# Turned probabilities behind the key matmuls, key weights on Pool, earlier loads, and a second batch spread by TensorE

**Profile.** One profiled execution on the slowest core, in us unless ns is written; L12 is line 12 of the kernel. 1 busy time (PEld: TensorE's weight loads), 2 busy tenths in 40 slices (PEclk: granted clock), 3 DMA queues, 4 the chain that ended last, 5 costly groups with the idle time before them and its releaser, 6 DMA issues.

```text
span 404.6 us, 14909 instructions
## 1 busy us (share of the span) xinstructions
PE 370.2 (92%) x5706; PEld 281.0 (69%) x5706; DVE 319.0 (79%) x447; ACT 279.9 (69%) x593; POOL 191.6 (47%) x232
## 2 busy tenths in 40 slices
PE   4958989999999999999999998999999999998875
PEld 3526626787878778687877787878777687776652
DVE  1565677989889888989888989889899988986611
ACT  2523544887787878778786887877777778776651
POOL 5533533554546453555555555545444554532221
PEclk9968999999999999999999999999999999999998
DMA  7583552355565655555554654545555555333321
GB/s 245 205 322 109 154 162 73 87 159 160 165 178 164 184 165 177 167 171 178 165 175 144 189 151 153 169 150 165 178 163 168 169 166 182 93 109 111 94 79 52
DMA packets 38216, 63.19 MB, mean 156 GB/s; under 512 B 8332, under 2 KB 17130, under 8 KB 37898
## 3 DMA queue, kind: packets, MB, share of 16 engines
q1 hardware_dynamic: 24474, 28.01, 25.6%
q10 hardware_dynamic: 13680, 34.30, 24.7%
HBM read 28.61 MB, written 8.50 MB: 92 GB/s over the span
## 4 chain that ended last, share of the span: by engine, by line
PE 61%; issue 12%; DMA 10%; POOL 8%; DVE 4%; ACT 3%; ACTq 1%; POOLq 0%; SPq 0%; DVEq 0%
PE ps_k L380 11%; PE ps_k L436 10%; DMA bc<-rows_dram 8%; PE ps L368 8%; PE ps_g L394 5%; PE ps_g L416 5%; PE ps_f L352 5%; PE ps_h L336 4%; PE ps_g L402 4%; PE ps_h L331 3%; POOL su L705 3%; PE ps_g L426 2%; POOL wu L731 2%; PE ps_g L357 2%; POOL wd L722 1%
## 5 line engine op out<-in xcount | busy, mean ns | idle before, releaser
L722 POOL TENSOR_TENSOR wd<-dpj,bc 128x128 f32<-128x128 f32 x32 | 14.6, 458 | 117.4 <-DMA bc<-rows_dram 110.2
L855 DVE SCALAR_TENSOR_TENSOR wk<-w3s,pa,bc 128x256 f32<-128x256 f32 x64 | 64.8, 1051 | 2.4 <-DMA bc<-rows_dram 2.4
L436 PE MATMUL ps_k<-su,wo 128*128 128x256 f32 x256 | 64.0, 392 | 1.2 <-ACT su L610 1.2
L380 PE MATMUL ps_k<-wk,x 128*128 128x256 f32 x256 | 62.6, 389 | 0.0
L368 PE MATMUL ps<-x,w 128*128 128x256 f32 x256 | 61.1, 382 | 1.0 <-DVE x L863 0.9
L699 POOL TENSOR_TENSOR x<-x,yc 128x512 f32<-128x512 f32 x32 | 40.8, 1274 | 38.3 <-DVE yc L869 38.3
L436 PEld LDWEIGHTS ps_k<-su,wo 128*128 128x128 f32 x256 | 45.9, 189 | 16.9 <-issue 10.7
L380 PEld LDWEIGHTS ps_k<-wk,x 128*128 128x128 f32 x256 | 47.2, 195 | 6.4 <-issue 1.0
L368 PEld LDWEIGHTS ps<-x,w 128*128 128x128 f32 x256 | 46.8, 192 | 7.0 <-ACT w L564 1.3
L590 ACT ACTIVATE y<-ps,cols,pa 128x256 f32<-128x256 f32 x64 | 32.7, 561 | 26.5 <-PE ps L368 26.3
L705 POOL TENSOR_TENSOR su<-su,sinv 128x512 f32<-128x512 f32 x32 | 33.7, 1052 | 27.6 <-DVE sinv L910 27.5
(11 more groups left out here) (94 smaller groups left out, 726.4 us busy)
## 6 DMA issues: line engine op xcount, KB each, us to landing
bc<-rows_dram ACTq DMA_DIRECT2D x30, 448.0 KB, 4.8
bk<-ct SPq DMA_DIRECT2D x128, 64.0 KB, 2.4
vx<-vt SPq DMA_DIRECT2D x128, 64.0 KB, 1.9
bv<-vx SPq DMA_DIRECT2D x128, 64.0 KB, 2.0
outT<-su ACTq DMA_DIRECT2D x32, 256.0 KB, 2.3
xin<-xT ACTq DMA_DIRECT2D x30, 256.0 KB, 3.7
su<-wdec ACTq DMA_DIRECT2D x1, 1935.0 KB, 9.0
su<-wdec ACTq DMA_DIRECT2D x1, 1920.0 KB, 9.9
```

Of the source, the lines that this page charges most:

```text
L380: mm = pe.matmul(ps_k[:, a * D:(a + 1) * D], x2[:, slot, c * S + a * P:c * S + (a + 1) * P], wk[:, par, c, :], start=(c == 0), stop=(c == ...
L436: mm = pe.matmul(ps_o[:, o * S:(o + 1) * S], wo[:, par, c, o * P:(o + 1) * P], ot[:, c * S:(c + 1) * S], start=(c == 0), stop=(c == C - 1) ...
L855: ins = dve.scalar_tensor_tensor(out=wk[:, par, c, :], in0=wks[:, c, :], scalar=pa[:, PA_STYLEK + c:PA_STYLEK + c + 1], in1=bc[:, par, R_D ...
```

**Starting point.**

| | before |
|---|---|
| median of 3 runs (lowest, highest) | 404.87 us (402.84, 406.77) |
| profiled execution, its time / its span | 406.49 us / 404.6 us |
| busy: PE, PEld, DVE, ACT, POOL | 92%, 69%, 79%, 69%, 47% |
| chain that ended last, by engine | PE 61%, issue 12%, DMA 10%, POOL 8%, DVE 4%, ACT 3% |
| PE busy in 20:40, 40:60, 100:220, 220:340 us | 13.50, 17.59, 116.52, 116.26 us |
| granted TensorE clock in the same stretches | 0.74, 1.00, 1.00, 1.00 |

**Computes.**

```python
dg, db = cond @ down_gamma, cond @ down_beta          # L0: down, relu, up
ug, ub = cond @ up_gamma, cond @ up_beta
x = x + (relu(x @ (down_project * dg + db)) @ (up_project * ug + ub) + x)

s1 = cond @ (affine_w / sqrt(128)).T + affine_b       # L1: modulated linear, clamp
d1 = rsqrt(sum((weight * s1) ** 2) + 1e-08)
x = x + clip(((x * s1) @ weight.T) * d1 + bias, -256, 256)

wk = k_w * sk; wk = wk * rsqrt(sum(wk ** 2) + 1e-08)  # L2: q = k = v = x @ wk.T + k_b
kx = (x @ wk.T + k_b).reshape(256, 16, 16)            # 16 heads; per token, heads attend to heads
A = softmax(einsum('nhd,njd->nhj', kx, kx) / 4)
x = x + (modulated_linear(A @ kx, so, o_w) + o_b)

U = (cond @ W_dec + b_dec).reshape(257, 30)           # L3: low rank
x = x + (x @ (U[:-1] @ V) + U[-1] @ V)
```

**Modification.** In a step, TensorE turns the probabilities behind the key matmuls in place of ahead of them, and ScalarE spreads the turned probabilities at the head of the next step. ScalarE issues the loads of `x` and of the row before y (the L1 activation), and the store after it. From batch 4 on, Pool makes `wk`, in two whole products between the down scaling and the up scaling, where VectorE made it in two fused operations. Batch 1's row is spread by TensorE and copied by ScalarE, as batch 0's was, and the key demodulations of batches 0 and 1 are spread by TensorE and read from PSUM; so the first broadcast loads are those of batches 2 and 3, issued by SP. TensorE's wait for the last decoder row moves from step 0 to step 2. The declarations of semaphores and their numbers are left out.

```diff
@@ -226,11 +227,14 @@
             sp.dma_start(xin[:, 1, :], xT[1].rearrange("p c s -> p (c s)")).then_inc(x_in[1], 16)
 
             sp.wait_ge(su_act, SA_ROWS)
+            sp.dma_start(rows_dram[:, 0:R_DK], rows[:, 0:R_DK]).then_inc(rows_out, 16)
             sp.wait_ge(su_dve, SU_ROWS)
-            sp.dma_start(rows_dram, rows[:, :]).then_inc(rows_out, 16)
-            sp.wait_ge(rows_out, 16)
-            sp.dma_start(bc[:, 0, R_DK:], rows_dram[0:1, R_DK:].to_broadcast([P, D])).then_inc(bc_in[0], 16)
-            sp.dma_start(bc[:, 1, :], rows_dram[1:2, :].to_broadcast([P, NROW])).then_inc(bc_in[1], 16)
+            sp.dma_start(rows_dram[:, R_DK:], rows[:, R_DK:]).then_inc(rows_out, 16)
+            sp.wait_ge(rows_out, 32)
+            for b in (2, 3):
+                after(sp, wd_ready, b - 2)
+                after(sp, wu_ready, b - 2)
+                sp.dma_start(bc[:, b - 2, :], rows_dram[b:b + 1, :].to_broadcast([P, NROW])).then_inc(bc_in[b - 2], 16)
...
@@ -274,7 +278,7 @@
-            first = cond[:, 0:1].to_broadcast([CD, P])
+            first, second = (cond[:, b:b + 1].to_broadcast([CD, P]) for b in range(2))
...
+
+            def second_scales():
+                pe.wait_ge(su_act, SA_ROWS)
+                pe.matmul(ps_g[:, 2, 0:2 * HID], second, gbd, start=True, stop=True)
+                pe.matmul(ps_l, second, gbu, start=True, stop=True).then_inc(su_pe, 1)
+
+            def first_key_demodulations():
+                pe.wait_ge(su_dve, SU_ROWS)
+                for b in range(2):
+                    mm = pe.matmul(ps_g[:, 0, b * D:(b + 1) * D], idn[0:B, b:b + 1].to_broadcast([B, P]), rows[:, R_DK:R_DK + D],
+                                   start=True, stop=True)
+                mm.then_inc(su_pe, 1)
...
@@ -449,8 +465,12 @@
                     scores(i + 1, (j + 1) % 2)
                 if has(i + 3):
                     key(i + 3, (j + 3) % UNROLL, (j + 1) % 2)
+                if i == -4:
+                    second_scales()
                 l1(i + 4)
                 if i == -4:
+                    first_key_demodulations()
+                    pe.wait_ge(bc1_ready, 2)
                     variances(ps_l, 2, x2[:, 1, :])
...
             def step(i, j):
                 if i == B:
                     out_proj(i - 1, (j + 1) % 2)
-                if i == 0:
+                if i == 2:
                     pe.wait_ge(su_dve, SU_LAST)
...
@@ -481,10 +501,10 @@
                     turn(i)
                 if has(i + 4):
                     l1(i + 4)
-                if has(i + 1):
-                    turn_probs(i + 1)
                 if has(i + 3):
                     key(i + 3, (j + 3) % UNROLL, (j + 1) % 2)
+                if has(i + 1):
+                    turn_probs(i + 1)
...
             def loads(b, par):
                 if has(b) and (not isinstance(b, int) or b >= 2):
                     load_x(b, par)
-                    load_bc(b, par)
+                    if isinstance(b, int) and b == 4:
+                        act.wait_ge(rows_out, 32)
+                    if not isinstance(b, int) or b >= 4:
+                        load_bc(b, par)
...
@@ -634,6 +657,9 @@
                 make_w1(i + 4)
                 if i == -4:
                     root(0, SU_VAR1)
+                    act.wait_ge(su_pe, SP_BC1)
+                    act.copy(bc[:, 1, 0:2 * HID], ps_g[:, 2, 0:2 * HID]).then_inc(bc1_ready, 1)
+                    act.copy(bc[:, 1, R_UG:R_UG + 2 * D], ps_l).then_inc(bc1_ready, 1)
                     put_demodulation()
...
@@ -645,13 +671,13 @@
                     act.dma_start(wds[:, P * K:], wdec[:, P * K:]).then_inc(ld_wdec[1], 16)
                     root(1, SU_VARO)
                 loads(i + 6, j % 2)
-                if has(i + 1):
-                    take_probs(i + 1)
 
             def step(i, j):
                 if isinstance(i, int) and i < 0:
                     fill(i, j)
                     return
+                if has(i):
+                    take_probs(i)
                 if isinstance(i, int) and i == B:
                     z(i - 1, (j + 1) % 2)
                 if has(i + 4):
@@ -672,13 +698,11 @@
                     z(i - 1, (j + 1) % 2)
                 if has(i):
                     take_turned(i)
+                loads(i + 6, j % 2)
...
                     y(i + 4)
-                if has(i + 1):
-                    take_probs(i + 1)
                 if has(i - 2):
                     store(i - 2, j % 2)
-                loads(i + 6, j % 2)
...
+            def make_wk(b, par):
+                after(pool, pa_ready, b)
+                after(pool, wk_ready, b - 1)
+                after(pool, key_done, b - 2)
+                pool.wait_ge(bc_in[par], pair_count(b - 2, par))
+                pool.tensor_tensor(wk[:, par, :, :], wks[:, :, :], bc[:, par, R_DK:R_DK + D].unsqueeze(1).to_broadcast([P, C, D]),
+                                   ALU.mult).then_inc(wk_half, 1)
+                after(pool, wk_half, b - 4)
+                pool.tensor_tensor(wk[:, par, :, :], wk[:, par, :, :], pa[:, PA_STYLEK:PA_STYLEK + C].unsqueeze(2).to_broadcast([P, C, D]),
+                                   ALU.mult).then_inc(wk_ready, 1)
...
             def scale_down(b, par):
-                if not isinstance(b, int) or b > 0:
-                    pool.wait_ge(bc_in[par], pair_count(b, par))
+                if isinstance(b, int) and b == 1:
+                    pool.wait_ge(bc1_ready, 1)
+                elif not isinstance(b, int) or b > 1:
+                    pool.wait_ge(bc_in[par], pair_count(b - 2, par))
...
             def scale_up(b, par):
                 row = bc[:, par, :]
+                if isinstance(b, int) and b == 1:
+                    pool.wait_ge(bc1_ready, 2)
...
@@ -745,6 +784,9 @@
                     return
                 if has(i + 5):
                     scale_down(i + 5, (j + 1) % 2)
+                if has(i + 4):
+                    make_wk(i + 4, j % 2)
+                if has(i + 5):
                     scale_up(i + 5, (j + 1) % 2)
...
             def make_wk(b, par):
-
                 after(dve, pa_ready, b)
                 after(dve, key_done, b - 2)
-                dve.wait_ge(bc_in[par], pair_count(b, par))
+                if b < 2:
+                    dve.wait_ge(su_pe, SP_DK)
+                    demod = ps_g[:, 0, b * D:(b + 1) * D]
+                else:
+                    dve.wait_ge(bc_in[par], pair_count(b - 2, par))
+                    demod = bc[:, par, R_DK:R_DK + D]
                 for c in range(C):
                     ins = dve.scalar_tensor_tensor(out=wk[:, par, c, :], in0=wks[:, c, :], scalar=pa[:, PA_STYLEK + c:PA_STYLEK + c + 1],
-                                                   in1=bc[:, par, R_DK:R_DK + D], op0=ALU.mult, op1=ALU.mult)
+                                                   in1=demod, op0=ALU.mult, op1=ALU.mult)
                 ins.then_inc(wk_ready, 1)
...
@@ -973,7 +1020,6 @@
                 if has(i - 2):
                     make_out(i - 2, j % 2)
                 if has(i + 4):
-                    make_wk(i + 4, j % 2)
                     clip(i + 4)
```

More of the change, by code:

```diff
@@ L137, in build @@
         ld_gamma, ld_wdec = sem("ld_gamma"), [sem("ld_wdec0"), sem("ld_wdec1")]
-        bc0_ready = sem("bc0_ready")
+        bc0_ready, bc1_ready = sem("bc0_ready"), sem("bc1_ready")
         rows_out = sem("rows_out")
@@ L148, in build @@
         pa_ready, pb_ready, w1_ready, wo_ready = sem("pa_ready"), sem("pb_ready"), sem("w1_ready"), sem("wo_ready")
-        wd_half, wu_half = sem("wd_half"), sem("wu_half")
+        wd_half, wu_half, wk_half = sem("wd_half"), sem("wu_half"), sem("wk_half")
         wd_ready, wu_ready, wk_ready = sem("wd_ready"), sem("wu_ready"), sem("wk_ready")
@@ L187, in build @@
         SA_SQK, SA_SQ, SA_ROOTK, SA_ROWS, SA_STY, SA_PA0, SA_ROOT1, SA_ROOTO = 1, 2, 3, 4, 5, 6, 7, 8
-        SP_STY, SP_BC0, SP_VARK, SP_ROWS, SP_VAR1, SP_VARO, SP_LAST = 1, 2, 3, 4, 5, 6, 7
+        SP_STY, SP_BC0, SP_VARK, SP_ROWS, SP_VAR1, SP_BC1, SP_DK, SP_VARO, SP_LAST = 1, 2, 3, 4, 5, 6, 7, 8, 9
         FIRST, LAST = 8, 26
@@ L483, in step @@
                     l1(i + 4)
+                if has(i + 3):
+                    key(i + 3, (j + 3) % UNROLL, (j + 1) % 2)
                 if has(i + 1):
                     turn_probs(i + 1)
-                if has(i + 3):
-                    key(i + 3, (j + 3) % UNROLL, (j + 1) % 2)
             for i in range(-4, 0):
```

**After the run.** Run time went up by 1.1%.

The changed kernel took 410.4 us (median of 20 runs) beside 405.3 us for the kernel before: 1.011 times as long, 95% interval 1.009 to 1.014. The ratio is of fast runs alone (those within 1.5% of the fastest run of their kernel, medians 409.5 and 405.0 us), the two medians before it are of all 20. The profiled execution took 411.7 us (span 409.9), 0.3% above that median, so its trace stands for it.

What follows compares the result with a forecast made beforehand. TensorE was taken as nearly full in steady steps, with a ring of broadcast, Pool, transposes and spread behind it; 404.9 - 6 (steady steps) - 5 (fill) = 394 us, range 386 to 401.

Steps and rivals of the forecast that it cites:

- The ring opens: Steady steps: late broadcast delays Pool, TensorE's transposes, ScalarE's spread, then the next broadcast; load lands some 2 us earlier.
- Pool can carry the key weights: Steady steps: two more 128x512 products add 2.1 us a batch to Pool and fit into what it idles.
- The spread fits at the head of the step: Next step's head: two spread instructions of 0.69 us, just about covered by the down and scores matmuls.
- The fill gains 5 us: Fill: broadcasts of 4.45 and 5.43 us on the chain, one replaced, one issued early; half of 9.9 us counted.
- about 6 us over 32: Steady steps: most of TensorE's 5.3 us matmul waits at the transposes per 23 batches comes back.
- The strongest way to the other side: Pool still late, spread delays attention and relu 0.4 us a step, 13 us against 5 won; over 1% slower: 0.07.

**Why the prediction was wrong.**

The forecast was 394 us (386 to 401), faster: 6 us from the steady steps and 5 us from the fill. Measured were 410.4 us, 1.1% slower.

**The ring opens: right in the main.** The prediction said that a late broadcast makes Pool late, Pool makes TensorE's transposes wait, and that the change breaks this. TensorE's waits for Pool at the transposes went from 5.6 us to none, Pool's wait for the broadcast from 79.0 to 13.8 us (100 to 340 us). With the spread moved to the head of the next step alone, the old order of TensorE kept, the kernel took 399.7 us (0.985 of before), and TensorE's waits for Pool there were 0.2 us. Pool itself still waited 74.1 us for the broadcast in that kernel, so what ended TensorE's wait was not an earlier landing.

**Pool can carry the key weights: right.** Predicted 2.1 us a batch; the two products took 1.28 and 1.04 us, 2.3 us in all, and TensorE waits for Pool nowhere. With them back on VectorE, behind x1 (the sum that ends L0) and not at their old place ahead of the clamp, and the loads left early, the kernel took 408.9 us with 16.1 us of waits for code, as many as the changed kernel's 16.2 us.

**The spread fits at the head of the step: right.** The move alone gained 1.5%.

**The fill gains 5 us: right.** The first key matmul of batch 4 came 4.7 us earlier; with the changed fill alone the kernel took 400.4 us, 0.989 of before.

**The step that failed** is the gain of "about 6 us over 32" batches in the steady steps. It counted what waits for the broadcast ("the load is issued before y, so it lands some 2 us earlier") and put at nothing, without a reason, what the moved transfers and work make wait: TensorE's own instructions. Between the first key matmuls of batches 4 and 31 the kernel lost 9.5 us in place of gaining. The broadcast did land earlier, by 3.1 us, and the waits that the 6 us were made of did go. But the 16 KB packets with TensorE's next 256 instructions start 1.46 us into the step (median) where they started at 0.32 us. Scores and attention use up instructions fastest, 128 in about 1 us each, so it is in the attention matmuls that TensorE stands without code: 16.2 us in 12 stops, against 1.8 us before. Each stop begins at an instruction count whole multiples of 256 apart from the others and ends 1.2 to 1.6 us after such a packet. That is the main cause of the measured outcome: 14.4 us of new waits for code, against 6.8 us of old waits at the transposes (for Pool and for ScalarE's copy) that went in the same stretch.

**What makes the code late** is shown in part. x (256 KB) and the broadcast (448 KB) now cross the DMA engines from 2.7 us ahead of a step's start to 1.4 us into it, and the store (256 KB), which went ahead of them before, lands behind them at 2.4 us. With the broadcast cut from 448 to 64 KB and nothing else in the program changed (the up scales and key demodulations of later batches are then left out), the waits fell to 10.7 us and the time to 400.4 us; with the loads issued 1.2 to 1.5 us further ahead, to 9.1 us and 402.2 us. Both runs left every other part of the change in place. So the early loads' traffic costs some 8 to 10 us in the changed kernel; 9 to 11 us of waits stay.

The loads' early place is not bad as such. With the loads alone put back, behind y and the store, the kernel took 430.2 us and the waits for code were 21.6 us: the loads were then issued 1.63 and 1.01 us ahead of the step, and the packets came 2.39 us into it, after x had landed (1.51 us). In the kernel before the loads were issued 0.94 and 0.34 us ahead, and the packet got in ahead of most of their bytes: ScalarE's queue took 6% of the engines from 3 to 1 us before the packet started, against 82% after. The moves in the steady step add up in this: x is issued 1.38 us ahead of the step when the spread is moved, 1.63 us when the key weights leave VectorE as well, and 3.64 us when the loads go ahead of y.

**The rival that is left** is the key weights' old place. With the loads back and VectorE making the key weights ahead of the clamp, as before, the kernel took 402.1 us with 9.6 us of waits for code; with the key weights alone moved on from there, to Pool, 430.2 us, and to VectorE behind x1, 429.3 us. In this last kernel the loads were issued 1.01 and 0.36 us ahead of the step, nearly as in the kernel before, and yet the packets started at 2.06 us and the waits were 21.1 us. So the loads' place does not by itself decide when the code comes. Why the key weights' place matters so much is not shown, and no run keeps them at their old place with the loads early.

**The strongest way to the other side** was put at 413 us, by Pool delivering late and the spread holding up the attention. The time came within 3 us of it by luck, for the mechanism was another: TensorE waited for neither.

Two more things stay open. The fill gains 1.1% alone, and so do the transposes behind the keys with the spread at the head, but with loads back and the key weights at their old place the two took 402.1 us, some 5 us more than the parts would give, with 9.6 us of waits for code; the eight matmuls that the fill adds shift the block borders by 16 instructions, and no run isolates that. And no trace shows when a block is asked for, only when its packet starts: that the packet waits behind load traffic, and is not also asked for later, rests on the thin broadcast and on the loads further ahead. Seven of the kernels share the changed program of TensorE, and with it the borders of the blocks. For three blocks TensorE begins the block ahead of them within 0.3 us of the step's start in all seven, and yet their packets start 1.0 to 1.2 us into the step with the thin broadcast, 1.3 to 1.7 us in the changed kernel and 2.4 to 2.9 us with the loads back; with the loads further ahead they start at 1.5 to 2.0 us, no earlier than in the changed kernel, so that run's gain comes from other blocks.

**What to carry to other kernels.**

A transfer that is moved earlier is priced by what it meets as well as by what waits for it; list what else uses the DMA engines in the stretch into which it moves, the engines' own code included. In a kernel with a long unrolled stream, "issue" waits in the middle of a run of small matmuls, at counts 256 instructions apart, were late code here: look for the instruction queue's packets around them. Time the parts of a change alone and together: here two parts gave 1.1% each and the whole was slower than none.

**What the hardware showed that was not expected.**

TensorE stood without instructions for 0.8 to 2.6 us at a time (up to 2.9 us with the loads put back and the key weights behind x1), in a kernel whose instruction queue has 0.8% of the DMA engines' time, and a data load cut from 448 to 64 KB took a third of these waits away. The Trainium skill, page "Runtime: NRT & Kernel Launch", section "Instruction fetch mechanics", says that an engine's code is refilled in 16 KiB blocks of 256 instructions through a DMA queue of the sequencer's own, at a cost that is mostly hidden. The trace agrees on the block (46 packets of 16,384 bytes, stops whole multiples of 256 apart) and not on the cost, 16.2 us of 409.9 here. The Trainium skill, page "DMA: Bandwidth & Descriptors", section "Issuing engines are not separate DMA queues", says that DMAs started by ScalarE, SyncE or GpSimd run on the same 16 engines and interleave. It does not speak of instruction packets; the traces here suggest that these are held up by the same traffic, as the packet's start moved from 1.46 to 0.75 us into the step when ScalarE's broadcast was made thin.

Long stops of TensorE also cost clock, though not each of them. In the kernel after, the granted clock fell from 1 to 0.5 (1.2 in place of 2.4 GHz) behind the stops of 2.60 and 1.65 us at 243 and 268 us, and did not behind one of 1.64 us at 189 us; with the loads put back alone it fell six times between 60 and 375 us, which is part of why 5 us more of waits came with 20 us more of time.
